# Expert rows of a mixture-of-experts layer: gathered after all tiles, or accumulated into x in DRAM tile by tile

**Trace summary.** One profiled execution on the slowest core, in us unless ns is written; L12 is line 12 of the kernel. 1 busy time (PEld: TensorE's weight loads), 2 busy tenths in 40 slices (PEclk: granted clock), 3 DMA queues, 4 the chain that ended last, 5 costly groups with the idle time before them and its releaser, 6 DMA issues. The chain is left out here.

```text
span 2385.1 us, 36905 instructions
## 1 busy us (share of the span) xinstructions
PE 1822.1 (76%) x11268; PEld 1241.3 (52%) x11268; DVE 1701.4 (71%) x2988; ACT 1129.9 (47%) x1680; POOL 800.8 (34%) x526
## 2 busy tenths in 40 slices
PE   1688999998670089999999205888999997488886
PEld 1334444443360079999999203344444443477886
DVE  3466667777538089999999644666767774888885
ACT  1255656665410066666666101555666655233322
POOL 2112222221005644444444561111111100366667
PEclk8579999999855589999999655899999999788888
DMA  4833333333002476666775324334333340100000
GB/s 146 246 98 97 103 101 99 87 81 88 1 2 99 158 251 223 219 219 226 228 227 192 89 86 115 94 100 109 95 85 93 85 107 29 48 10 14 13 13 23
DMA packets 164455, 262.32 MB, mean 110 GB/s; under 512 B 19584, under 2 KB 97152, under 8 KB 164224
## 3 DMA queue, kind: packets, MB, share of 16 engines
q1 hardware_dynamic: 158240, 244.63, 34.9%
q0 software_dynamic: 6144, 16.79, 2.2%
HBM read 183.24 MB, written 87.82 MB: 114 GB/s over the span
## 5 line engine op out<-in xcount | busy, mean ns | idle before, releaser
L630 DVE TENSOR_REDUCE mx_l<-side_bank_l 128x1 f32<-128x512 f32 x1024 | 650.1, 684 | 293.0 <-PE side_bank_l L707 293.0
L578 ACT ACTIVATE probs_l<-s_bank_l 128x1024 f32<-128x1024 f32 x512 | 520.0, 1026 | 356.7 <-PE s_bank_l L802 354.1
L707 PE MATMUL side_bank_l<-ks_l,qs_l 48*128 48x512 f32 x1024 | 430.6, 501 | 85.7 <-DMA ks_l<-rowsK_l 67.7
L707 PEld LDWEIGHTS side_bank_l<-ks_l,qs_l 48*128 48x128 f32 x1024 | 179.3, 199 | 432.8 <-DVE mx_l L630 235.4
L802 PE MATMUL s_bank_l<-qs_l,ks_l 49*128 49x512 f32 x1024 | 348.9, 460 | 40.9 <-DMA qs_l<-mrow_l 39.2
L1613 POOL TENSOR_TENSOR e_w_lo<-e_w_raw,e_w_hi 128x512 fp32r<-128x512 f32 x156 | 219.8, 1409 | 274.1 <-ACT e_w_hi L1634 274.0
L760 PE MATMUL o_bank_l<-probs_l,v_ones_l 128*32 128x512 f32 x2048 | 286.9, 634 | 1.3 <-ACT probs_l L578 0.8
L1647 ACT ACTIVATE e_h_raw<-e_h_bank,e_b 128x256 f32<-128x256 f32 x312 | 148.4, 476 | 162.0 <-PE e_h_bank L1715 90.3
L1634 ACT ACTIVATE e_w_hi<-e_w_raw 128x512 fp32r<-128x512 f32 x312 | 194.4, 625 | 56.3 <-DMA e_w_raw<-w_dram 56.3
L1699 DVE TENSOR_TENSOR e_h_lo<-e_h_raw,e_h_hi 128x256 fp32r<-128x256 f32 x312 | 197.8, 634 | 4.2
L1713 PE MATMUL e_y_bank<-e_w_hi,e_h_hi 128*128 128x256 f32 x624 | 184.1, 295 | 10.2 <-DVE e_h_lo L1699 7.2
(11 more groups left out here) (233 smaller groups left out, 3771.7 us busy)
## 6 DMA issues: line engine op xcount, KB each, us to landing
e_w_raw<-w_dram SPq DMA_DIRECT2D x78, 1024.0 KB, 7.2
qs_l<-rowsQ_l SPq DMA_DIRECT2D x128, 192.0 KB, 3.5
ks_l<-rowsK_l SPq DMA_DIRECT2D x128, 192.0 KB, 4.5
rowsK_l<-k_hi_l SPq DMA_DIRECT2D x64, 256.0 KB
rowsQ_l<-q_hi_l SPq DMA_DIRECT2D x64, 256.0 KB
e_z<-z_rows SPq DMA_DIRECT2D x39, 256.0 KB, 2.7
y_rows<-e_y SPq DMA_DIRECT2D x39, 256.0 KB, 3.4
rowsK_l<-k_lo_l SPq DMA_DIRECT2D x32, 256.0 KB
```

Of the source, the lines that this page charges most:

```text
L578: nc.scalar.activation(probs[:, kt, 2 * pl:2 * pl + 2, :], s_bank[u % 2][:, :, :], ACT.Exp, scale=SCALE).then_inc(exp_done, 1)
L630: nc.vector.tensor_reduce(mx[:, g, at:at + 1], side_bank[bank][:, :], AX_X, ALU.max).then_inc(free["mx"], 1)
L707: nc.tensor.matmul(side_bank[bank][:, :], qs[rows_of, pair, t * P:(t + 1) * P], ks[rows_of, pair, :], start=True, stop=True).then_inc(full ...
```

**Starting point.**

| what | value |
|---|---|
| time, median of 3 runs | 2390.4 us (2387.41 to 2397.97) |
| the profiled execution's own time | 2386.95 us |
| its span in the profile | 2385.1 us |
| mean granted TensorE clock | 0.853 of full speed |
| busy, share of the span | PE 76%, DVE 71%, ACT 47%, POOL 34% |
| HBM read / written | 183.24 MB / 87.82 MB |

**Computes.**

```python
x = x + _L0_xattn_ref(_layernorm(x), ctx_512, ...)
x = x + _L0_ffn_ref(_layernorm(x), router_w, router_b, w1, b1, w2, b2)
x = x + _L1_xattn_ref(_layernorm(x), ctx_512, ...)
x = x + _L1_ffn_ref(_layernorm(x), w_gate, w_up, w_down)
```

```python
logits = jnp.einsum('bsd,de->bse', x, router_w) + router_b
top_vals, top_idx = jax.lax.top_k(logits, 2)
keep = jax.nn.one_hot(top_idx, E, dtype=logits.dtype).sum(-2) > 0
gating = jax.nn.softmax(jnp.where(keep, logits, NEG_INF), axis=-1)
h = jax.nn.relu(jnp.einsum('td,edh->eth', xf, w1) + b1[:, None, :])
y = jnp.einsum('eth,ehd->etd', h, w2) + b2[:, None, :]
out = jnp.einsum('etd,te->td', y, gf)
```

**Patch.** Each row of `z_rows` grows from 256 to 258 floats: the token's number and its gate travel with it. Slots that no token takes are filled beforehand with a number past the last token and a gate of zero, so these rows are added to spare rows. `moe_route` also writes x from `x_sb` to `x_sum` in DRAM, and the scatter is cut in two halves, with a wait between them, as the gate of the second choice takes the place of the first. In `moe_experts`, z is double buffered, POOL copies token and gate out of each tile, ACT scales the tile's rows by the gate in two instructions, and POOL adds them to `x_sum` by two indirect DMAs with `compute_op=ALU.add`, one tile late. `y_rows` and its store are gone. `moe_combine` is gone; `first_stage`, which also loads x at the start of the program, loads it from `x_sum` and takes the statistics.

```diff
-def first_stage(nc, x_sb, shift, rstd, x_in, x_load, ident_load, weights):
+def first_stage(nc, x_sb, shift, rstd, x_in, x_load, turn, plain, weights, tag, nowhere=None):
...
                     if t % TB == 0:
-                        dve.wait_ge(x_load[t // TB], 16)
+                        dve.wait_ge(x_load[t // TB], 16 * (turn + 1))
...
+                for b in range(B):
+                    sp.dma_start(x_sum[b * S:(b + 1) * S, :].rearrange("(t p) d -> p t d", p=P),
+                                 x_sb[:, b * TB:(b + 1) * TB, :]).then_inc(x_kept, 16)
+                sp.wait_ge(x_kept, 16 * B)
...
             for c in range(TOPK * NT):
+                if c == NT:
+                    pool.wait_ge(scattered, 16 * NT)
+                    nc.gpsimd.tensor_copy(first_gate, second_gate[:, :]).then_inc(regated, 1)
+                    pool.wait_ge(regated, 1)
                 nc.gpsimd.indirect_dma_start(z_rows, bass.IndirectOffsetOnAxis(ap=slot[:, c:c + 1], axis=0),
                                              z[:, c % NT, :], None).then_inc(scattered, 16)
...
-            def store(i, r):
-                sp.wait_ge(y_made, i + 1)
-                sp.dma_start(y_rows[bass.ds(i * SLOT_TOKENS, SLOT_TOKENS), :].rearrange("(t p) d -> p t d", p=P),
-                             y[r][:, :, :]).then_inc(y_stored[r], 16)
...
+            def keep(i, half, r):
+
+                pool.wait_ge(z_load[r], half * 16 + 16)
+                reached(pool, y_scaled, i - 1)
+                pool.sem_inc(past_wait, 1)
+                nc.gpsimd.tensor_copy(token[r][:, :], z[r][:, :, D])
+                nc.gpsimd.tensor_copy(gate[r][:, :], z[r][:, :, D + 1]).then_inc(kept, 1)
+
+            def add_rows(i, r):
+                pool.wait_ge(y_scaled, i + 1)
+                pool.wait_ge(kept, i + 1)
+                reached(pool, added, i * ST * 16)
+                pool.sem_inc(past_wait, 1)
+                for j in range(ST):
+                    nc.gpsimd.indirect_dma_start(x_sum, bass.IndirectOffsetOnAxis(ap=token[r][:, j:j + 1], axis=0),
+                                                 y[r][:, j, :], None, compute_op=ALU.add).then_inc(added, 16)
+
             def body(i, half, r, first, last):
+                for s in range(1, 2 * PIECES, 2):
+                    if not last:
+                        low_odd(i + 1, 1 - r, s)
+                    if s == 3 and not first:
+                        add_rows(i - 1, 1 - r)
                 if not last:
-                    for s in range(1, 2 * PIECES, 2):
-                        low_odd(i + 1, 1 - r, s)
+                    reached(pool, added, i * ST * 16)
+                    keep(i + 1, half + r, 1 - r)
...
+            def scale(i, r):
+                act.wait_ge(y_made, i + 1)
+                act.wait_ge(kept, i + 1)
+                for j in range(ST):
+                    last = nc.scalar.activation(y[r][:, j, :], y[r][:, j, :], ACT.Copy, scale=gate[r][:, j:j + 1])
+                last.then_inc(y_scaled, 1)
+
             def body(i, half, r, first, last):
                 for c in range(HC):
-                    relu(i, r, c)
+                    relu(i, half, r, c)
+                    if not first and c == LAG + 1:
+                        scale(i - 1, 1 - r)
...
-                reached(dve, y_stored[r], half * 16)
+                dve.wait_ge(b2_load[r], half * 16 + 16)
+                reached(dve, added, (i - 1) * ST * 16)
...
-def moe_combine(nc, x_sb, shift, rstd, slot, gates, y_rows, weights):
...
+        nowhere = sb("nowhere", [P, ST, ZW - D])
+        ends = z_rows[:, D:ZW].rearrange("(i t p) w -> t p i w", t=ST, p=P)
+        fill = [(ends[t], nowhere[:, t, :].unsqueeze(1).broadcast_to([P, SLOT_TILES, ZW - D]), filler)
+                for t in range(ST)]
...
-            moe_combine(nc, x_sb, shift, rstd, slot, gates, y_rows, weights)
+            first_stage(nc, x_sb, shift, rstd, x_sum[0:B * S, :].rearrange("(b s) d -> b s d", b=B), x_load, 1, [],
+                        weights, "a1")
```

More of the change, by code:

```diff
@@ L195, in _ @@
                                  x_in[b].rearrange("(t p) d -> p t d", p=P)).then_inc(x_load[b], 16)
-                dst, src, done = ident_load
-                sp.dma_start(dst, src).then_inc(done, 16)
+                for dst, src, done in plain:
+                    sp.dma_start(dst, src).then_inc(done, 16)
                 weights.load(sp)
-                sp.wait_ge(done, 16)
+                for _, _, done in plain:
+                    sp.wait_ge(done, 16)
             @block.gpsimd
             def _(pool):
+                if nowhere is not None:
+                    nc.gpsimd.memset(nowhere[:, :, :], 0.0).then_inc(cleared, 1)
+                    pool.wait_ge(cleared, 1)
+                    nc.gpsimd.iota(nowhere[:, :, 0], [[P, ST]], base=B * S, channel_multiplier=1,
+                                   allow_small_or_imprecise_dtypes=True).then_inc(cleared, 1)
+                    pool.wait_ge(cleared, 2)
                 weights.blank(nc.gpsimd)
@@ L1276 @@
 SLOTS = SLOT_TILES * SLOT_TOKENS
+ZW = D + 2
 HC = HX // P
@@ L1281, with moe_route @@
 WHOLE = 2.0 ** 23
-def moe_route(nc, x_sb, ident, shift, rstd, route_in, filler_done, z_rows, slot, gates, tile_expert,
-              fp4_in, fp4_kept):
+def moe_route(nc, x_sb, ident, shift, rstd, route_in, filler_done, z_rows, x_sum, tile_expert, fp4_in, fp4_kept):
     router_w, router_b, before_in, expert_in, tile_in = route_in
@@ L1300, in moe_route @@
         tile_id = sb("tile_id", [P, SLOT_TILES])
-        z = sb("z", [P, NT, D])
+        slot = sb("slot", [P, TOPK * NT], U32)
+        z = sb("z", [P, NT, ZW])
+        second_gate = sb("second_gate", [P, NT])
         zT = sb("zT", [P, 2, 2, KD, P])
@@ L1333, in moe_route @@
         scattered = sem("scattered")
+        regated = sem("regated")
+        x_kept = sem("x_kept")
         chain_sem = sem("chain")
         loads = 5
+        first_gate = z[:, :, D + 1]
         with nc.Block() as block:
@@ L1348, in _ @@
                 nc.gpsimd.memset(ones[:, :], 1.0).then_inc(ones_ready, 1)
+                nc.gpsimd.iota(z[:, :, D], [[P, NT]], base=0, channel_multiplier=1,
+                               allow_small_or_imprecise_dtypes=True)
             @block.vector
@@ L1471, in moe_route, with moe_experts @@
         fp4_weights(nc, ident, fp4_in, fp4_kept, scatter)
-def moe_experts(nc, ident, tile_expert, weights, z_rows, y_rows):
+def moe_experts(nc, ident, tile_expert, weights, z_rows, x_sum):
     w1_in, b1_in, w2_in, b2_in = weights
@@ L1492, in moe_experts @@
         b1, b2 = ring("b1", [P, HC]), ring("b2", [P, D])
-        z = sb("z", [P, ST, D])
+        z = ring("z", [P, ST, ZW])
+        token, gate = ring("token", [P, ST], U32), ring("gate", [P, ST])
         zT_hi, zT_lo = ring("zT_hi", [P, KD, SLOT_TOKENS], F32R), ring("zT_lo", [P, KD, SLOT_TOKENS], F32R)
@@ L1504, in moe_experts @@
         w2_load = [sem(f"w2_load{r}") for r in range(2)]
-        b_load = sem("b_load")
-        z_load = sem("z_load")
+        b1_load = [sem(f"b1_load{r}") for r in range(2)]
+        b2_load = [sem(f"b2_load{r}") for r in range(2)]
+        z_load = [sem(f"z_load{r}") for r in range(2)]
         w1_high, w2_high = sem("w1_high"), sem("w2_high")
@@ L1516, in moe_experts @@
         y_made = sem("y_made")
-        y_stored = [sem(f"y_stored{r}") for r in range(2)]
+        y_scaled = sem("y_scaled")
+        kept = sem("kept")
+        added = sem("added")
+        past_wait = sem("past_wait")
         def h_bank_of(c):
@@ L1561, in load_weights, with load_b1, load_b2 @@
                              w2_in[bass.ds(e, 1)].rearrange("a (c p) d -> p (a c) d", p=P)).then_inc(w2_load[r], 16)
-            def load_biases(i, r):
+            def load_b1(i, r):
                 e = expert_of(i)
-                reached(sp, h_made, (i - 1) * HC + 1)
+                reached(sp, h_made, (i - 1) * HC)
+                sp.dma_start(b1[r][:, :], b1_in[bass.ds(e, 1)].rearrange("a p c -> p (a c)")).then_inc(b1_load[r], 16)
+            def load_b2(i, r):
+                e = expert_of(i)
@@ L1577, in store, with load_tokens @@
-            def store(i, r):
-                sp.wait_ge(y_made, i + 1)
-                sp.dma_start(y_rows[bass.ds(i * SLOT_TOKENS, SLOT_TOKENS), :].rearrange("(t p) d -> p t d", p=P),
-                             y[r][:, :, :]).then_inc(y_stored[r], 16)
+                             .rearrange("p a d -> p (a d)")).then_inc(b2_load[r], 16)
+            def load_tokens(i, r):
+                reached(sp, z_turned, i - 1)
+                reached(sp, kept, i - 1)
+                sp.dma_start(z[r][:, :, :], z_rows[bass.ds(i * SLOT_TOKENS, SLOT_TOKENS), :]
+                             .rearrange("(t p) d -> p t d", p=P)).then_inc(z_load[r], 16)
@@ L1582, in body @@
             def body(i, half, r, first, last):
                 ahead = not isinstance(i, int) or i + AHEAD < SLOT_TILES
+                if not last:
```

(59 more changed lines are left out.)

20 lines of the change are left out of this document (7 added, 13 removed).

**Outcome.** Slower: a run takes 2.6% more time than it did.

The changed kernel takes 2451.84 us (median of 4 runs, 2451.24 to 2452.32), the kernel before 2388.9 us beside it: a ratio of 1.0258, with a 95% interval of 1.0233 to 1.0282. It is slower by 63 us. The profiled execution of the changed kernel has a span of 2450.3 us, against 2385.1.

What follows compares the result with a forecast made beforehand. The prediction took DVE (98.88 of 100 us busy) and PE (97.70) to bound the experts' steady part. Its sum was 2390 - 58 (gathers) + 12 (experts) + 3 (scatter) + 3 (filling) = 2350 us, 8 times in 10 between 2326 and 2386.

Steps and rivals of the forecast that it cites:

- What the gathers cost: Between the last expert product and the second attention: replacing the 64 gathers by a load of x removes 58 us.
- ACT has room for two more instructions and POOL for two more indirect DMAs of about 1 us per tile: Experts' stage: ACT (67.50) and POOL (46.15 of 100 us busy) can take these; estimated 0.3 us in each of 39 tiles, 12 us.
- The slower case that was named: Experts' stage: indirect DMAs hold DVE 1 us each and scaling reaches DVE and PE; 2 us per tile, 2416 us; slower 0.07.
- The evidence brought against this case: In the old gathers' stage, DVE took 477 ns per add beside an issuing POOL, said to speak against DMAs holding DVE.
- The filling of z_rows in smaller pieces may cost 3 us: Under the first attention: filling z_rows in smaller pieces may add 3 us.
- The scatter: Scatter, alone with POOL at about 1.25 us per DMA: gains one drain and a copy, adding 3 us.

**Why the prediction was wrong.**

The main cause of the measured outcome, 2452 us against 2389, is the experts' stage: each of its 39 tiles takes 14.5 us where it took 12.35, 85 us in all. DVE was busy for 99% of a tile before, so what a tile has gained, 2.2 us, shows in DVE's time, in two parts.

- **1.3 us are new idle time of DVE.** ACT's scaling of the rows stands in front of the next step of hidden values, and waits there 2.2 us for DVE's `e_y`; so the hidden values come late to DVE and PE. Moving the scaling two steps later, with POOL's order held the same and all the work done, takes 2463.4 us down to 2424.4, and DVE's idle time from 1.38 to 0.29 us per tile.
- **0.9 us are DVE instructions that last longer.** POOL's two accumulating DMAs have two subtractions of weights right behind them, and during these a DVE instruction of 0.42 us lasts 3.56 us. With the two DMAs left out, DVE's busy time per tile is 12.29 us, against 13.12 in the changed kernel and 12.24 before the change. That kernel takes 2404.9 us; 33 us of what it gains lie in the experts' stage.

The first attention adds 31 us, and the stage that replaced the gathers gives 58 back.

Point by point:

- **What the gathers cost: right.** The prediction took 58 us off for the 64 gathers after the last tile. From the last expert product to the first product of the second attention it is 42.8 us now and was 100.7: 57.9 us less. The way there was right too: x was to be loaded 12 us after the last product, and its load is issued 13 us after it, and moves 249 GB/s where 266 were assumed.
- **"ACT has room for two more instructions and POOL for two more indirect DMAs of about 1 us per tile": this is the step that failed.** It was priced at 0.3 us per tile, 12 us in all, and measured 2.2 us per tile, 85 us. Both engines did have the time (ACT was busy 67% and POOL 46% of the stage). But their queues are in order. On ACT the scaling waits 2.2 us, and the next relu is behind it. On POOL the adds wait 3.8 us for the scaled rows and take 3.5 us more, at 1.6 us per DMA and not 1, and two subtractions queue up behind them, which then hold DVE for 3.1 us; apart from each other and from the adds they had held it for about 1 us each.
- **The place matters, but it is not all.** With the gates left out in both kernels, moving the same DMAs from before the third weight subtraction to before the fourth (and the copies with them) brings 2439.8 us down to 2396.5. At the better place DVE is still busy for 0.7 us per tile more than before the change: the one subtraction right behind the adds holds it for 2.2 us.
- **The two causes hide each other.** Removing the scaling alone gives 12 us: DVE's idle time falls by 1.1 us per tile, and its busy time rises by 0.9. Moving the adds to the tile's end alone costs 12 us: the pair of subtractions behind them only becomes another pair, and DVE's wait for hidden values stays.
- **The slower case that was named** said 2 us per tile, 2416 us: the indirect DMAs were to hold DVE while POOL issues them, and the scaling was to reach DVE and PE. The scaling did. The DMAs did not hold DVE in the way that was meant: beside the first of the two, DVE's instructions keep 0.42 and 0.68 us. But the long hold goes with them, and where the gates are left out it begins 0.6 us before the subtractions, while the second is still being issued. So the size of 2 us was close for reasons that were only in part the right ones. The evidence brought against this case, DVE's adds at 477 ns beside POOL issuing plain gathers, had no subtraction right behind the DMAs, and so could not show this.
- **"The filling of z_rows in smaller pieces may cost 3 us": mis-sized, it cost 31 us.** The first attention ends 31.4 us later. SP takes 43.0 us to issue the three transfers of the rows, in pieces of 1 KB, where it took 1.9 in pieces of 56 and 64 KB, and PE waits 41.0 us at a stretch, against 11.2, for inputs whose load is issued behind them. The transfers in 8-byte pieces fill the DMA engines from 80 to 100 us at 65 GB/s. With these moved to the routing stage the kernel took 2432.0 us, 20 less; the first attention then still ends 18.5 us late, and SP still takes 33.9 us for the rows.
- **The scatter** was priced at 3 us; from first to last of its 64 DMAs it takes 5.6 us more (95.2 against 89.6), and the routing ahead of it takes 3.8 less, so the experts begin 1.7 us later by this stage.

With the measured terms the prediction's sum would have read 2390 - 58 + 85 + 31 + 2 = 2450.

What stays open: why a subtraction right behind accumulating DMAs holds DVE for longer, and whether the end of the second DMA or the subtraction itself does it. No run puts another instruction, or a pause, between them. The 1 KB pieces of the filling were not taken away alone, and the 5 us that the second attention takes longer have no cause shown. A kernel that does all the work, with the scaling late and the adds in that gap, was not tried.

**What to carry to other kernels.**

An engine at 46% busy has room only at certain places of its queue. Before giving it work, write down what that work waits for, how long it then runs, and which instruction stands behind it; if that one feeds a saturated engine, the wait and the work are both paid. Look for the idle stretch that the queue already has, in front of a late input, and put the new work there.

Where one engine bounds a stage, split the time of one round into its busy and its idle time, before and after. New idle time asks what came late; a longer busy time for the same instructions asks who held them. Here the two parts had different causes, and an experiment on one of them alone moved the total by only 12 us.

And a background transfer is background by its bytes only if its pieces are large: count its pieces, look at how long the issuing engine takes for it, and at what that engine must issue next.

**What the hardware showed that was not expected.**

- An indirect DMA that accumulates takes POOL 1.55 us to issue, also at the end of the stage where DVE is idle; the plain gathers took 0.97 us and the plain scatter at least 0.96.
- One POOL subtraction of 128x512 held DVE for 1.0 us, and two in a row, away from the adds, for 1.1 us each. Right behind two accumulating DMAs one held it for 2.2 to 2.4 us and two in a row for 3.1 to 3.6: a cast of 0.28 us lasted 3.92 us.
- How late the accumulating transfers land did not matter: with the gates left out in both, a tile took 13.13 us with a median of 7.2 us to landing, and 14.37 us with 4.1.
- The same 10 MB filled by three DMAs took SP 1.9 us to issue in pieces of 56 and 64 KB, and 43.0 us in pieces of 1 KB behind the 8-byte pieces (33.9 us without these in front).
